# The tanh form of Gelu as one activation out of the accumulators in an adaLN block with top-k routing

## The chip, the cores and the metric

The kernel runs on one core of a Trainium2 chip. The metric is the time of one execution on the device in microseconds (us). The engines are named as the profile names them: PE (TensorE, matmuls; PEld its weight loads), DVE (VectorE), ACT (ScalarE), POOL (GpSimd) and SP (SyncE, which only issues DMAs here).

## The reference

Eight batches of 1024 tokens of 256 channels go through two parts. The first is a masked linear attention with 16 heads, whose output is normed and added. The second is a part over the 127 tokens of each batch that a router scores highest: they are gathered, go through a small attention with RoPE and through an MLP, and are put back in place. The MLP is what the change touches:

```python
def _gelu(x):
    return jax.nn.gelu(x, approximate=True)
...
        x1 = x_sel + o
        x2 = x1 + jax.nn.gelu(rmsnorm(x1, ln2) @ w1) @ w2
        proc = x2 * w_sel[..., None]
        out = jnp.zeros_like(x).at[bidx, sel_idx].set(proc)
        return out + x * (1.0 - sel_mask)[..., None]
```

`w1` is 256x1024 and `w2` is 1024x256. The tanh form of Gelu is 0.5 u (1 + tanh(sqrt(2/pi) (u + 0.044715 u^3))).

## The kernel before

The attention part works on tiles of 128 tokens, one tile a **slot**, 8 slots a batch, 64 slots in all. Each engine has its own program with the same loops: batch 0, then a hardware loop over batches 1 to 6, then batch 7, then a tail. In `slot_work` of each engine stands, in a fixed order written out by hand, that engine's share of slot i: the softmax of q and k of the next slot, the projections, the scores (`scores_a` for two of four head rows, `scores_b` for the rest), the masked scores in `stage` (DVE L1550 and L1565), the running state `Sc` and `Sbd` (POOL), the sums (PE L887 and L895), the normed output `o_n` (DVE L1608), the gated output `og` (POOL L621); and, one slot behind, the tail of the tile before: `tail_1` and `tail_2` on PE, and on DVE two layernorms (L1472 to L1517), whose reciprocal roots POOL computes with a power (`power`, L551; `rstd3`, `rstd4`, and `rstd2` for the tile three slots ahead).

A slot's work on DVE begins with the copy L1530. The first slot of a batch is slot 0.

The part over the selected tokens, `ffn(b, part)`, is cut into about thirty parts. The parts of batch b run during batch b + 1, at **hooks**: each slot has four of them, 4i - 1, 4i, 4i + 1 and 4i + 2, at the same places of the order on all engines, and `PART_AT` says which part runs at which hook. Hooks 0 to 2 of a batch hold no part; hooks 27 to 30 lie in slot 7. The parts of batch 7 have no batch to run beside: they run one after the other at the end of the program.

The parts that the change touches, before it: `w1` (hook 27): PE's matmuls into the banks 6 and 7 of the accumulators, ACT's copy to `g3` and ACT's Square to `g2` (L1254 to L1256). `inner` (28): DVE makes 0.0447 u^2 + 1, scaled, and multiplies by u. `gelu` (29): ACT's Tanh, and DVE's (1 + tanh) u. `gT` and `w2` (30): PE transposes the result into banks 6 and 7 (L1027), ACT copies it to `gT`, PE multiplies by `Wf_2` (L1033), DVE makes `y2` and `yo` (L1784, L1786), and POOL scatters `yo` to the output (`scatter`, L645 to L652). The factor 0.5 lies in `Wf_2`, which `scale_rest` halves once in batch 0.

On PE the expert part shares banks 6 and 7 with the attention part. `settle(b, h)` makes PE wait, at places 4i and 4i + 1, until the last part before it has been read out of the banks; the table `readers` names the semaphore for each part. At hook places 4i + 2 and 4i + 3 PE waits for `u_ready`.

POOL waits, at the end of slot 7, until the scatter of that batch has landed:

```python
                hook(4 * i + 2)
                if i == NT - 1 and not first:
                    pool.wait_ge(pool_const, 1)
                    pool.wait_ge(s["scattered"], b * 16)
```

Table loads of ACT are put in by the compiler, ahead of an activation whose function isn't in the loaded table.

Of the kernel before, what the change touches and what calls it, by code (L numbers as in the profile page):

```python
# [7 lines left out]
ALU = mybir.AluOpType  # L8
ACT = mybir.ActivationFunctionType
# [65 lines left out]
def adaln_kernel(nc, x, in_ln_w, in_ln_b, q_ln_w, q_ln_b, k_ln_w, k_ln_b, out_ln_w, out_ln_b,  # L75
# [4 lines left out]
    DC = D // P  # L80
# [24 lines left out]
    with ctx:  # L105
        def sb(name, shape, dt=F32):
            return ctx.enter_context(nc.sbuf_tensor(name, shape, dt))

        def sem(name):
            return ctx.enter_context(nc.semaphore(name))  # L110
# [5 lines left out]
        ps = ctx.enter_context(nc.psum_tensor("ps", [P, 8, 512], F32))  # L116
# [27 lines left out]
        Wf_2 = sb("Wf_2", [P, FC, D])  # L144
# [127 lines left out]
        foT = sb("foT", [P, DC, P])  # L272
        y1 = sb("y1", [P, D])
        hn2 = sb("hn2", [P, D])
        hn2T = sb("hn2T", [P, DC, P])
        gT = qkfT[:].rearrange("p n g t -> p (n g) t")
# [9 lines left out]
        g2, g3 = bigf[:, 2048:3072], bigf[:, 3072:4096]  # L286
# [55 lines left out]
                 "msel_psum hnT_psum hnT_ready msel_ready ang_ready trig_ready qkv_psum rope_ready vf_ready "  # L342
                 "fT_psum fT_ready s_psum s_used ss_ready se_ready "
                 "a_psum a_used pre_used qk_used y1_ready w2_used pv_psum fo_ready foT_psum foT_ready wo_psum fms2 "
                 "frms2 w1_out hn2_ready hn2T_psum hn2T_ready w1_psum sq_ready inner_ready ftanh_ready g_ready gT_psum "
                 "gT_ready w2_psum yo_ready scattered").split()
        s = {n: sem(n) for n in names}
        dve_links, pool_links, act_links = sem("dve_links"), sem("pool_links"), sem("act_links")
# [1 line left out]
        setup_links = sem("setup_links")  # L350

        DVE_LINKS, POOL_LINKS, ACT_LINKS = 144, 21, 1
        FDVE_LINKS, FPOOL_LINKS = 54, 0

        block = ctx.enter_context(nc.Block())

# [345 lines left out]
        def _(pe):  # L702
# [197 lines left out]
            def ffn(b, part):  # L900
# [129 lines left out]
                if part == "w2":  # L1030
                    pe.wait_ge(s["gT_ready"], b + 1)
                    for c in range(FC):
# [6 lines left out]
                       "mask": "mT_ready", "mask_sel": "msel_ready", "hnT": "hnT_ready", "qkv": "qk_used",  # L1039
                       "rope": "fT_ready", "scores0": "s_used", "scores1": "s_used", "probs0": "a_used",  # L1040
                       "probs1": "a_used", "values": "fo_ready", "foT": "foT_ready", "wo": "y1_ready",
                       "hn2T": "hn2T_ready", "w1": "w1_out", "gT": "gT_ready", "w2": "w2_used"}

            def settle(b, h):

# [44 lines left out]
        def _(act):  # L1090
            link, step, sync, at = counted(act, act_links)
# [108 lines left out]
            def ffn(b, part):  # L1200
                kk = slice(0, K)

                def copy(dst, src, ready, done, func=ACT.Copy):
                    act.wait_ge(ready, b + 1)
                    act.activation(dst, src, func).then_inc(done, 1)  # L1205

                six7 = ps[:, 6:8, :].rearrange("p b (c t) -> p (b c) t", c=4)
                if part == "wbc":
                    copy(w_bc.rearrange("p (c t) -> p c t", t=P), six7, s["wbc_psum"], s["wbc_ready"])
                if part in ("rank0", "rank1"):  # L1210


                    n = int(part[-1])
                    act.wait_ge(s["wbc_ready"], b + 1)
                    for c in ((0,), (1, 2))[n]:
                        flink(act.activation(w_junk, w_bc, ACT.Sign, bias=nwf[:, c:c + 1],  # L1216
                                             accum_out=sgn[:, 0, c:c + 1]))
                        flink(act.activation(w_junk, w_junk, ACT.Square, accum_out=sgn[:, 1, c:c + 1]))  # L1218
                    if n == 1:
                        act.activation(sgn[:, :, 0:3], sgn[:, :, 0:3], ACT.Copy, scale=0.5  # L1220
                                       ).then_inc(s["rank_ready"], 1)
                if part == "mask":
                    copy(mrowT[:, :, 0:K], six7[:, :, 0:K], s["mT_psum"], s["mT_ready"])
                if part == "mask_sel":
                    copy(msel[kk, 0:K], ps[kk, 7, 0:K], s["msel_psum"], s["msel_ready"])
                if part == "hnT":
                    copy(hnT[:, :, 0:K], six7[:, 0:DC, 0:K], s["hnT_psum"], s["hnT_ready"])
                if part == "qkv":
                    act.wait_ge(s["ang_ready"], b + 1)
                    act.activation(trig[kk, :, :], ang[kk, :, :], ACT.Sin).then_inc(s["trig_ready"], 1)  # L1230
                    copy(vf[kk, :, 0:FD], ps[kk, 7, 0:D].rearrange("p (h e) -> p h e", e=FD), s["qkv_psum"],
                         s["vf_ready"])
                if part == "rope":
                    copy(qkfT[:, :, :, 0:K].rearrange("p n g t -> p (n g) t"), six7[:, :, 0:K], s["fT_psum"],
                         s["fT_ready"])
                if part in ("scores0", "scores1"):
                    n = int(part[-1])
                    act.wait_ge(s["ss_ready"], 2 * b + n + 1)
                    for r in (2 * n, 2 * n + 1):
                        for g in range(4):  # L1240
                            ins = act.activation(SE[kk, r, g, 0:K], SS[kk, r, g, 0:K], ACT.Exp,
                                                 bias=smx[kk, r, g:g + 1])
                    ins.then_inc(s["se_ready"], 1)
                if part in ("probs0", "probs1"):
                    n = int(part[-1])
                    act.wait_ge(s["a_psum"], 2 * b + n + 1)
                    act.activation(AT[kk, 2 * n:2 * n + 2, :, 0:K].rearrange("p r g t -> p (r g) t"),
                                   six7[kk, :, 0:K], ACT.Copy).then_inc(s["a_used"], 1)
                if part == "foT":
                    copy(foT[:, :, 0:K], six7[:, 0:DC, 0:K], s["foT_psum"], s["foT_ready"])  # L1250
                if part == "hn2T":
                    copy(hn2T[:, :, 0:K], six7[:, 0:DC, 0:K], s["hn2T_psum"], s["hn2T_ready"])
                if part == "w1":
                    f2 = "p (b n) -> p b n"  # L1254
                    copy(g3[kk, :].rearrange(f2, b=2), ps[kk, 6:8, :], s["w1_psum"], s["w1_out"])
                    copy(g2[kk, :], g3[kk, :], s["w1_out"], s["sq_ready"], ACT.Square)  # L1256
                if part == "gelu":
                    copy(g2[kk, :], g2[kk, :], s["inner_ready"], s["ftanh_ready"], ACT.Tanh)
                if part == "gT":
                    copy(gT[:, :, 0:K], six7[:, :, 0:K], s["gT_psum"], s["gT_ready"])  # L1260

            def batch(b, first, last):
                def hook(h):
                    if not first:
                        for part in hook_parts(h):
                            ffn(b - 1, part)
                for i in range(NT):
                    slot_work(b, i, first, last, hook)
# [25 lines left out]
        def _(dve):  # L1294
            link, step, sync, at = counted(dve, dve_links)
# [81 lines left out]
            def scale_rest(n):  # L1377

                if n < DC:
                    step(dve.tensor_scalar(Wf_qkv[:, n, :], Wf_qkv[:, n, :], ln12[:, 0, n:n + 1], None, ALU.mult))  # L1380
                    step(dve.tensor_scalar(Wf_1[:, n, :], Wf_1[:, n, :], ln12[:, 1, n:n + 1], None, ALU.mult))
                else:
                    step(dve.tensor_scalar(Wf_2[:], Wf_2[:], 0.5, None, ALU.mult))
                sync()

            def aggregate(k, n, ready):
# [10 lines left out]
            def ln_1b():  # L1397
                aggregate(0, 0, var1)
# [120 lines left out]
            def slot_work(b, i, first, last, hook):  # L1519
# [20 lines left out]
                if ahead:  # L1540
                    sync()
                    ln_1b()
                if first and 3 <= i <= 3 + DC:
                    scale_rest(i - 3)
                hook(4 * i)
                gating(t)
# [66 lines left out]
            def ffn(b, part):  # L1613
                kk = slice(0, K)
                fl = flink
# [118 lines left out]
                if part in ("scores0", "scores1"):  # L1734

                    n = int(part[-1])
# [23 lines left out]
                if part == "hn2":  # L1760
                    dve.wait_ge(s["frms2"], b + 1)
                    dve.tensor_scalar(hn2[kk, :], y1[kk, :], frs[kk, 2:3], None, ALU.mult).then_inc(s["hn2_ready"], 1)
                if part == "inner":

                    cg = float(np.sqrt(2.0 / np.pi))
                    dve.wait_ge(s["sq_ready"], b + 1)
                    fl(dve.tensor_scalar(g2[kk, :], g2[kk, :], 0.044715 * cg, cg, ALU.mult, ALU.add))
                    dve.tensor_tensor(g2[kk, :], g2[kk, :], g3[kk, :], ALU.mult).then_inc(s["inner_ready"], 1)  # L1768
                if part == "gelu":
                    dve.wait_ge(s["ftanh_ready"], b + 1)  # L1770
                    dve.scalar_tensor_tensor(g3[kk, :], g2[kk, :], 1.0, g3[kk, :], ALU.add, ALU.mult  # L1771
                                             ).then_inc(s["g_ready"], 1)
                if part == "plain":

                    fl(dve.scalar_tensor_tensor(yo[kk, :], hs[kk, :], ws[kk, 1:2], mod_f[kk, 2, :], ALU.mult,
# [77 lines left out]
PART_AT = {3: ["wf"], 4: ["wbc"], 5: ["rank0"], 6: ["rank1"], 7: ["least"], 8: ["thr"], 9: ["place"], 10: ["index"],  # L1853
           13: ["gathered"], 14: ["norm"], 15: ["hn"], 16: ["hnT"], 17: ["qkv"], 18: ["rope"], 19: ["mask"],
           20: ["mask_sel", "scores0"], 21: ["scores1"], 22: ["probs0"], 23: ["probs1"], 24: ["values"],
           25: ["foT", "plain", "wo", "hn2"], 26: ["hn2T"], 27: ["w1"], 28: ["inner", "with_y1"], 29: ["gelu"],
           30: ["gT", "w2"]}
PARTS = [part for place in sorted(PART_AT) for part in PART_AT[place]]


# [33 lines left out]
```

## Time and profile before

| | us |
|---|---|
| median of 3 runs | 1890.68 (1885.41 to 1907.33) |
| the profiled execution | 1897.12 |
| its span | 1895.4 |
| PE busy | 1613.3 (85%) |
| DVE busy | 1336.2 (70%) |
| POOL busy | 779.0 (41%) |
| ACT busy | 574.2 (30%) |

The busy shares are means over the whole program. In batches 1 to 7, PE's share is nine tenths of every slice; in the last 150 us, where only the expert part of batch 7 is left, it falls to four tenths. All intervals below are counted in us from the start of the span. The granted clock of PE has two levels, 1.00 (2.4 GHz) and 0.50 (1.2 GHz); the mean over the span is 0.857.

### The profile page before, as it was taken

How to read it: one execution, taken by the hardware profiler on the slowest of the kernel's cores; microseconds unless marked ns; L12 is line 12 of the kernel's file. 1: busy time of each engine (PE TensorE's matmuls, PEld its weight loads, DVE VectorE, ACT ScalarE, POOL GpSimd, SP SyncE). 2: the span in 40 equal slices, each digit the busy share in tenths (PEclk: the TensorE clock that was granted, in tenths of full speed). 3: DMA queues.
4: the chain of work that ended last, by engine and by line, in shares of the span. 5: the costliest groups of instructions: out<-in, count | busy, mean ns of one | idle time of the engine just before them, and what ended most of it. 6: DMA issues, size and time to landing. Idle time of an engine off the chain costs nothing. (4 is left out here: it accounts for less than half of the span.)

```text
span 1895.4 us, 40743 instructions
## 1 busy us (share of the span) xinstructions
PE 1613.3 (85%) x15384; PEld 1172.5 (62%) x15384; DVE 1336.2 (70%) x3476; ACT 574.2 (30%) x1060; POOL 779.0 (41%) x991
## 2 busy tenths in 40 slices
PE   3499999998889999998989988899899989898254
PEld 1267766666657666676667666676666766676143
DVE  6578787876886767867787768867787668865321
ACT  3323242431333232332324223232323323232121
POOL 3445545344353435434363344434453442633200
PEclk8699988998898988989789888889898888898555
DMA  6000011101010011100110010100101010100100
GB/s 188 20 13 29 23 41 20 30 18 44 10 35 21 19 35 18 38 18 16 35 35 24 12 41 13 34 19 20 39 16 34 18 34 17 32 13 12 20 11 3
DMA packets 66014, 52.89 MB, mean 28 GB/s; under 512 B 32400, under 2 KB 59680, under 8 KB 65824
## 3 DMA queue, kind: packets, MB, share of 16 engines
q1 hardware_dynamic: 40608, 43.77, 7.5%
q0 software_dynamic: 25216, 6.49, 2.1%
q8 instruction: 131, 2.15, 0.5%
q14 instruction: 59, 0.48, 0.1%
HBM read 32.13 MB, written 17.87 MB: 26 GB/s over the span
## 5 line engine op out<-in xcount | busy, mean ns | idle before, releaser
L551 POOL TENSOR_TENSOR rs<-ve,nhalf 128x1 f32<-128x1 f32 x256 | 155.9, 615 | 758.0 <-DVE ve L1390 707.0
L895 PEld LDWEIGHTS ps<-v_aug,stage 128*128 128x128 f32 x2048 | 271.8, 215 | 0.4
L895 PE MATMUL ps<-v_aug,stage 128*128 128x33 f32 x2048 | 271.7, 294 | 0.0
L739 PE MATMUL ps<-Whl,zT 128*128 128x512 f16 x512 | 210.3, 411 | 10.0 <-ACT zT L1141 10.0
L741 PE MATMUL ps<-Whl,zT 128*128 128x512 f16 x512 | 207.4, 405 | 0.0
L742 PE MATMUL ps<-Whl,zT 128*128 128x512 f16 x512 | 205.0, 400 | 0.0
L1153 ACT ACTIVATE qk_e<-qk_e,w_max 128x512 f32<-128x512 f32 x128 | 92.2, 720 | 352.0 <-DVE qk_e L1436 316.5
L797 PE MATMUL ps<-qkt 32*128 32x128 f32 x2048 | 157.5, 291 | 10.8 <-DVE stage L1550 10.5
L797 PEld LDWEIGHTS ps<-qkt 32*128 32x128 f32 x2048 | 132.2, 193 | 34.9 <-issue 16.5
L789 PE MATMUL ps<-Wo_s,ogT 128*128 128x256 f32 x512 | 142.9, 428 | 0.7 <-ACT ogT L1164 0.7
L1428 DVE TENSOR_REDUCE qk_max<-ps 128x16 f32<-128x512 f32 x128 | 88.0, 688 | 71.7 <-PE ps L749 69.9
L789 PEld LDWEIGHTS ps<-Wo_s,ogT 128*128 128x128 f32 x512 | 104.0, 211 | 20.7 <-ACT ogT L1164 0.9
L1147 ACT ACTIVATE zhl<-z 128x256 f16<-128x256 f32 x64 | 26.7, 417 | 233.4 <-DVE z L1422 233.4
L739 PEld LDWEIGHTS ps<-Whl,zT 128*128 128x128 f16 x512 | 52.6, 103 | 71.4 <-issue 36.6
L742 PEld LDWEIGHTS ps<-Whl,zT 128*128 128x128 f16 x512 | 53.1, 104 | 70.2 <-issue 17.1
L810 PE MATMUL ps<-stage,qk_e 128*32 128x128 f32 x2048 | 94.3, 343 | 0.0
L571 POOL TENSOR_TENSOR qkt<-qkt,dec_q 128x512 f32<-128x512 f32 x64 | 86.3, 1348 | 0.0
L621 POOL TENSOR_TENSOR og<-o_n,gate 128x512 f32<-128x512 f32 x64 | 82.4, 1287 | 5.1 <-DVE o_n L1608 5.1
L1530 DVE COPY qkt<-ps 128x512 f32<-128x512 f32 x64 | 44.2, 690 | 56.8 <-PE ps L817 45.1
L1466 DVE SCALAR_TENSOR_TENSOR gate<-tanh_p,ps 128x512 f32<-128x512 f32 x64 | 43.9, 686 | 54.6 <-ACT tanh_p L1160 53.5
L887 PE MATMUL ps<-Sbd,qkt 128*128 128x132 f32 x512 | 81.6, 306 | 0.0
L810 PEld LDWEIGHTS ps<-stage,qk_e 128*32 128x32 f32 x2048 | 69.8, 137 | 17.8 <-issue 15.2
(317 smaller groups left out, 3430.8 us busy)
## 6 DMA issues: line engine op xcount, KB each, us to landing
xt<-in_L_attn_x_dram SPq DMA_DIRECT2D x64, 128.0 KB, 2.2
out_dram<-ob SPq DMA_DIRECT2D x64, 128.0 KB, 1.7
x_rows<-x SPq DMA_DIRECT2D x64, 128.0 KB, 3.1
mod_b<-mod_rows SPq DMA_DIRECT2D x8, 640.0 KB, 4.7
mod_f<-mod_rows SPq DMA_DIRECT2D x8, 384.0 KB, 5.2
Wf<-in_L_ffn_w_dram SPq DMA_DIRECT2D x2, 1024.0 KB, 10.8
mod_a<-mod_rows SPq DMA_DIRECT2D x8, 256.0 KB, 3.6
big<-in_L_wmod_dram SPq DMA_DIRECT2D x1, 1536.0 KB
```

The lines of the kernel that those rows point to most:

```text
L551: pool.tensor_tensor(dst, src, nhalf[0:dst.shape[0], :], ALU.pow).then_inc(done, 1)
L571: pool.tensor_tensor(qTd, qT, dec_q[:], ALU.mult).then_inc(qd_ready, 1)
L621: pool.tensor_tensor(og[:].rearrange("p (g r e) -> p g r e", g=G, r=4), o_n[:].rearrange("p (g r e) -> p g r e", g=G, r=4), gate[:].rearra ...
L739: pe.matmul(ps[:, bank, :], zT[:, i % 2, 0, c, :], Whl[:, 0, c, nn], start=(first and c == 0), stop=False)
L741: pe.matmul(ps[:, bank, :], zT[:, i % 2, 0, c, :], Whl[:, 1, c, nn], start=False, stop=False)
L742: mm = pe.matmul(ps[:, bank, :], zT[:, i % 2, 1, c, :], Whl[:, 0, c, nn], start=False, stop=(not first and c == DC - 1))
L789: mm = pe.matmul(ps[:, 1, 0:D], ogT[:, c, :], Wo_s[:, c, :], start=(c == 0), stop=(c == EC - 1))
L797: mm = pe.matmul(ps[:, 2 + r % 2, g * P:(g + 1) * P], ksT[q, g, :], qT[q, g, :], start=True, stop=True)
L810: mm = pe.matmul(ps[q, 3, g * P:(g + 1) * P], key_columns(i % 2, slice(0, P), r, g), smear_mix[:, 4 * r + g, :], start=(g == 0), stop=True ...
L895: mm = pe.matmul(ps_sums[:, g // 2, 4 * (g % 2) + r, :], probs[:, r, g, :], v_aug[:, 4 * r + g, :], start=False, stop=True, skip_group_che ...
L1153: act.activation(rows, rows, ACT.Exp, scale=w_max[:, n:n + 1]).then_inc((q_exp, k_exp)[n], 1)
L1428: step(dve.tensor_reduce(qk_max[:, n, :], ps[:, n, :].rearrange("p (h d) -> p h d", d=HD), AX, ALU.max))
```

## The change

The copy out of the accumulators becomes the activation Gelu in its tanh form, and its result goes straight to `g3`. Square, Tanh and the three passes of DVE are gone, with their semaphores, and so is the halving of `Wf_2`. `gT` moves from hook 30 to hook 28 and `w2` from hook 30 to hook 29, on all engines. `inner` and `gelu` no longer exist. POOL's wait for the landed scatter stays where it was.

```diff
@@ -1039,7 +1039,7 @@
-                       "hn2T": "hn2T_ready", "w1": "w1_out", "gT": "gT_ready", "w2": "w2_used"}
+                       "hn2T": "hn2T_ready", "w1": "g_ready", "gT": "gT_ready", "w2": "w2_used"}
@@ -1251,11 +1251,8 @@
                 if part == "w1":
-                    f2 = "p (b n) -> p b n"
-                    copy(g3[kk, :].rearrange(f2, b=2), ps[kk, 6:8, :], s["w1_psum"], s["w1_out"])
-                    copy(g2[kk, :], g3[kk, :], s["w1_out"], s["sq_ready"], ACT.Square)
-                if part == "gelu":
-                    copy(g2[kk, :], g2[kk, :], s["inner_ready"], s["ftanh_ready"], ACT.Tanh)
+                    copy(g3[kk, :].rearrange("p (b n) -> p b n", b=2), ps[kk, 6:8, :], s["w1_psum"], s["g_ready"],
+                         ACT.Gelu_apprx_tanh)
@@ -1379,8 +1376,6 @@
-                else:
-                    step(dve.tensor_scalar(Wf_2[:], Wf_2[:], 0.5, None, ALU.mult))
@@ -1760,16 +1755,6 @@
-                if part == "inner":
-
-                    cg = float(np.sqrt(2.0 / np.pi))
-                    dve.wait_ge(s["sq_ready"], b + 1)
-                    fl(dve.tensor_scalar(g2[kk, :], g2[kk, :], 0.044715 * cg, cg, ALU.mult, ALU.add))
-                    dve.tensor_tensor(g2[kk, :], g2[kk, :], g3[kk, :], ALU.mult).then_inc(s["inner_ready"], 1)
-                if part == "gelu":
-                    dve.wait_ge(s["ftanh_ready"], b + 1)
-                    dve.scalar_tensor_tensor(g3[kk, :], g2[kk, :], 1.0, g3[kk, :], ALU.add, ALU.mult
-                                             ).then_inc(s["g_ready"], 1)
@@ -1853,8 +1838,7 @@
-           25: ["foT", "plain", "wo", "hn2"], 26: ["hn2T"], 27: ["w1"], 28: ["inner", "with_y1"], 29: ["gelu"],
-           30: ["gT", "w2"]}
+           25: ["foT", "plain", "wo", "hn2"], 26: ["hn2T"], 27: ["w1"], 28: ["with_y1", "gT"], 29: ["w2"]}
```

## Rows read from the trace of the kernel before

**Rows 1.** The page: busy us of each engine, share of the span, instructions.

```profile
PE 1613.3 (85%) x15384; PEld 1172.5 (62%) x15384; DVE 1336.2 (70%) x3476; ACT 574.2 (30%) x1060; POOL 779.0 (41%) x991
```

**Rows 2.** PE's waits over the span: us in total, times, longest.

```profile
PE ps L878 <- POOL v_dec L575: 35.4, 13, 4.6
...
PE ps L797 <- DVE stage L1550: 10.5, 10, 1.4
```

**Rows 3.** POOL from batch 1 to 2, timeline: start us, us, instruction [idle before].

```profile
439.16 1.27 POOL L621 TENSOR_TENSOR og<-o_n,gate 128x512 f32<-128x512 f32 x1 [0.74 <-DVE o_n L1608]
441.71 2.65 POOL L651 DMA_INDIRECT out_dram<-yo,idx_o  x1 [1.27 <-DVE yo L1786]
453.54 0.57 POOL L551 TENSOR_TENSOR rs<-ve,nhalf 128x1 f32<-128x1 f32 x1 [9.18 <-DMA out_dram<-yo,idx_o]
...
455.30 0.80 POOL L575 TENSOR_TENSOR v_dec<-v_aug,dec_v 128x264 f32<-128x264 f32 x1
```

**Rows 4.** The scatter's line L651: issue to landing, all eight.

```profile
DMA to landing us min/median/max: 9.9/10.6/11.3
```

**Rows 5.** Slot 0 of batch 2: stretch, its us, busy us by engine, PEclk, DMA.

```profile
440.00:452.70 12.70, 12.70 (x115) 7.61 (x112) 7.78 (x15) 4.83 (x8) 3.08 (x2) 1.00 0.08 16
452.70:456.20 3.50, 0.02 (x1) 0.00 (x0) 2.06 (x2) 0.00 (x0) 2.66 (x4) 0.80 0.00 0
456.20:468.40 12.20, 12.15 (x112) 11.30 (x116) 7.24 (x26) 1.29 (x3) 7.12 (x10) 0.50 0.20 60
```

**Rows 6.** DVE's copy L1530 in slots 0 and 1 of batches 1, 2, 7.

```profile
235.40 0.68 DVE L1530 COPY qkt<-ps 128x512 f32<-128x512 f32 x1
254.18 0.69 DVE L1530 COPY qkt<-ps 128x512 f32<-128x512 f32 x1
442.65 0.69 DVE L1530 COPY qkt<-ps 128x512 f32<-128x512 f32 x1 [1.94 <-issue]
468.89 0.69 DVE L1530 COPY qkt<-ps 128x512 f32<-128x512 f32 x1 [1.94 <-PE ps L817]
1536.21 0.68 DVE L1530 COPY qkt<-ps 128x512 f32<-128x512 f32 x1
1563.73 0.69 DVE L1530 COPY qkt<-ps 128x512 f32<-128x512 f32 x1 [2.15 <-PE ps L817]
```

**Rows 7.** ACT in slot 7 of batch 1: Square, then the keys' Exp.

```profile
414.52 1.06 ACT L1205 ACTIVATE big<-big 127x1024 f32<-127x1024 f32 x1
417.85 0.72 ACT L1153 ACTIVATE qk_e<-qk_e,w_max 128x512 f32<-128x512 f32 x1 [2.27 <-DVE qk_e L1436]
```

**Rows 8.** Table loads: Sin's group (busy us, mean ns, idle); Exp's in the tail.

```profile
L1230 ACT ACT_TABLE_LOAD x8 | 10.3, 1283 | 0.1
...
1829.06 1.28 ACT L1241 ACT_TABLE_LOAD   x1
1834.48 2.44 ACT L1241 ACTIVATE big<-big,smx 127x127 f32<-127x127 f32 x8 [4.14 <-DVE smx L1745]
```

**Rows 9.** PE in slot 7 of batch 1: first scores, `tail_2`, `w2`.

```profile
418.67 1.16 PE L797 MATMUL ps<-qkt 32*128 32x128 f32 x16
...
425.15 1.99 PE L789 MATMUL ps<-Wo_s,ogT 128*128 128x256 f32 x8
...
432.34 3.72 PE L1033 MATMUL ps<-Wf,qkfT 128*127 128x256 f32 x16 [1.10 <-ACT qkfT L1205]
```

**Rows 10.** DVE in slot 7 of batch 1: `rstd3` used, sums, last `w2` step.

```profile
431.50 0.48 DVE L1494 SCALAR_TENSOR_TENSOR x<-t,rs,xb 128x256 f32<-128x256 f32 x1
...
437.89 0.17 DVE L1605 TENSOR_TENSOR den<-den,ps 128x16 f32<-128x16 f32 x1 [1.82 <-PE ps L895]
...
439.44 1.27 DVE L1786 TENSOR_TENSOR yo<-yo,y 127x256 f32<-127x256 f32 x1
```

**Rows 11.** After batch 7: DVE's L1494, and PE's gT transposes.

```profile
1764.13 0.48 DVE L1494 SCALAR_TENSOR_TENSOR x<-t,rs,xb 128x256 f32<-128x256 f32 x1 [7.12 <-POOL rs L551]
...
1872.53 1.96 PE L1027 MATMUL ps<-ident,big 127*128 127x127 f32 x8 [6.61 <-DVE big L1771]
```

More of the change, by code:

```diff
@@ L344, in adaln_kernel @@
                  "a_psum a_used pre_used qk_used y1_ready w2_used pv_psum fo_ready foT_psum foT_ready wo_psum fms2 "
-                 "frms2 w1_out hn2_ready hn2T_psum hn2T_ready w1_psum sq_ready inner_ready ftanh_ready g_ready gT_psum "
+                 "frms2 hn2_ready hn2T_psum hn2T_ready w1_psum g_ready gT_psum "
                  "gT_ready w2_psum yo_ready scattered").split()
@@ L352, in adaln_kernel @@
         DVE_LINKS, POOL_LINKS, ACT_LINKS = 144, 21, 1
-        FDVE_LINKS, FPOOL_LINKS = 54, 0
+        FDVE_LINKS, FPOOL_LINKS = 53, 0
         block = ctx.enter_context(nc.Block())
@@ L1542, in slot_work @@
                     ln_1b()
-                if first and 3 <= i <= 3 + DC:
+                if first and 3 <= i < 3 + DC:
                     scale_rest(i - 3)
```

## The prediction, made before the changed kernel had run

> **What bounds the kernel now.** I read four views, from coarse to fine. The page's busy line [rows 1] says which engine is fullest: PE, 85% of the span, with DVE at 70% and ACT at 30%. Work taken from ACT or DVE therefore pays only where PE, or the end of the program, waits for it. So the second view is the list of PE's waits [rows 2]. Its longest entry isn't the expert part's arithmetic but `v_dec`, a small product of POOL: 35.4 us in 13 waits. Another is `stage` of DVE, ten waits of up to 1.4 us.
>
> The third view is POOL's order of work around the end of a batch [rows 3]. After `og` of slot 7, POOL issues the scatter of the expert rows (L651, 2.65 us), and then does nothing for 9.18 us, until those rows have landed: that is the wait on `scattered` at the end of slot 7 (L629). Only then come the power of `rs`, the decay of q and `v_dec`, for which PE is waiting. The scatter's own entry [rows 4] says that it takes 9.9 to 11.3 us to land. What it costs PE stands in three stretches [rows 5]: PE is busy throughout 440.0 to 452.7 with the granted clock at 1.00 (2.4 GHz), has next to nothing to do for 3.5 us, and then works for 12.2 us, fully busy, at a clock of 0.50 (1.2 GHz). The wait is paid twice, as idle time and as matmuls at the lower level.
>
> The fourth view gives the price: the starts of DVE's copy L1530, one per slot [rows 6]. The first slot of batch 1 follows a batch without an expert part, so nothing is scattered before it: 254.18 - 235.40 = 18.78 us. The first slot of batch 2, which does follow a scatter, takes 468.89 - 442.65 = 26.24 us, that of batch 7 takes 27.52. There are six such slots, 25.2 to 27.5 us, mean 26.15. Their hooks (0 to 2) are empty in every batch, so it is the same work: 26.15 - 18.78 = 7.4 us each.
>
> **The change, part by part.** *ACT.* Per expert part, one pass out of the accumulators stays one pass (copy becomes Gelu); Square and Tanh go, 1.06 us each [rows 7]. Against that stand table loads. The trace has a load of 1.28 us at each of the eight Sins [rows 8] and at the Exp that follows one, and none where Exp, Tanh, Sign, Square and Copy alternate. No row shows whether Gelu shares a table with Exp. Bounds: no load, or one before each of 8 Gelus and one before the next Exp in batches 1 to 6, 14 loads, 18 us of ACT. I take the 14. Does any lie on the path? In slot 7, ACT then does load, Gelu, load where it did copy and Square: +2 x 1.28 - 1.06 = +1.5 us. It was idle for 2.27 us there, waiting for DVE's shifted keys [rows 7], so the loads are covered; without that cover they'd cost up to 1.5 us in each of six batches, 9 us. In the tail the load before an Exp ran at 1829.06 and its Exp began at 1834.48, after 4.14 us of idle time [rows 8]: a load doesn't wait for what its function waits for. So Gelu's load goes behind w1's matmuls and costs nothing. Gelu itself has no row; the nearest is Square over the same 127x1024, 1.06 us, and I take that. At twice that it would add 1 us once, in the tail, where nothing hides it; less than a copy it won't be.
>
> The rule of the Trainium skill that speaks against this change (page "ScalarE: Activation LUTs", sections "What ACT_TABLE_LOAD costs" and "Table sets: the hidden batching unit") is to group functions by table set, since every switch costs about 2.66 us, a load of 1.28 plus a drain of 1.38; it lists the tanh form of Gelu apart from Exp's set. The trace agrees with the 1.28 and shows no drain behind it.
>
> *DVE.* Three passes go (L1767, L1768, L1771). The first two stand before `stage` of the heads 0 to 1 (L1550), the third after that of the others. The setup's pass over `Wf_2` also goes: 2048 columns, once, so by Square's 1.06 us for 1024 between nothing (hidden by PE) and 2 us; PE being the fuller engine, I count nothing.
>
> *Moved: gT from hook 30 to 28, w2 from 30 to 29, on PE, ACT, DVE and POOL.* PE's eight gT transposes (1.1 us) now stand ahead of the first scores. Gelu is long done (ACT was through with Square at 415.6 [rows 7] and is through with Gelu 0.3 later, PE comes there when it used to begin the scores, 418.67 [rows 9]), so they don't wait; they use up the time that PE lost to `stage` [rows 2], which DVE now delivers earlier. The new wait, `gT_ready` ahead of `tail_1`, is for one ACT copy of 1.0 us that runs under 1.1 us of scores: 0.2 us at most. The old wait for that copy, 1.10 us before w2 [rows 9], goes. So PE reaches hook 29 when it used to reach `tail_2`, at 425.15 [rows 9], and does w2's 3.72 us first: `y_psum` comes at about 430.7, not 427.1.
>
> *The scatter* is moved past POOL's powers for `rstd3`, `rstd4`, `rstd2`, past z_low, the store's product and sum, Sbd and `og`. This is the part that can hurt. w2 ends at 425.15 + 3.72 = 428.9, DVE's two small products (0.48 each, as L1494 of the same size [rows 10]) give `yo_ready` at 429.8, the DMA starts up to 1.27 later, as it did [rows 3], so 431.1, and holds POOL for 2.65: 433.7. Behind it waits the power for `rstd3`, 0.57: 434.3. DVE's L1494, which needs it, stood at 431.50 [rows 10]. By `y_psum` alone it would be due after five small steps of DVE, 2.3 us by that same row, at 433.0. So it is 2.8 us late, 1.3 of them by POOL. From there DVE ran to L1605, where it was idle for 1.82 us waiting for PE's sums [rows 10]; PE's sums now come earlier. L1605 goes to 437.89 - 1.82 + 2.8 = 438.9, `o_n` is done 1.2 later at 440.05. The two w2 products that ended at 440.71 [rows 10] are no longer behind it, so with the same 1.94 us of loop overhead [rows 6] the next batch's L1530 starts at 442.0, 0.65 earlier. PE, which has its bias matmul waiting for `o_n`, gets there at about 440.4: it just doesn't stall.
>
> *The landing.* Issued at 431.1, the rows are down by 442.4 at the latest (11.3 [rows 4]). POOL comes to the wait after `og`, at about 441.5. One microsecond is left of 9.18, and POOL has slack: `v_dec` is 2.6 us of work behind it [rows 3], PE wants it at 452. So the slot runs as that of batch 1 did: -7.4.
>
> *The end.* After batch 7, the same landing holds back the last tile's `rstd3`: DVE is idle for 7.12 us before L1494 [rows 11]. That goes, and with it slot 7's waits of PE for `gT` (1.1) and `stage` (1.3), since PE's sums end that slot: 9.5. In the last expert part everything is serial: PE is idle for 6.61 us between w1 and the gT transposes [rows 11]; with one pass of 1.06 and the hand-overs it is 1.1: 5.5.
>
> **Sum.** Six boundaries at 0.65 + 7.4 = 8.05 make 48; the end 9.5 + 5.5 = 15; together 63 us. The profiled execution took 1897.1 us (span 1895.4), 6.4 above the median of the runs, 1890.7. That gives 1834 against the profiled one and 1828 against the median.
>
> **Rivals.** *The wait goes, the low clock doesn't* (15%): some short idle time near the boundary, such as the 1.8 us of loop overhead, brings the clock down as the wait did. Against it: that overhead is there today, and the clock reads 1.00 behind it [rows 5]. Then each boundary gives the wait (3.5 us [rows 5]) and 0.65, 25 in all, with the end 40: 1851.
>
> *POOL becomes the bound of slot 7* (12%): if the scatter holds the powers 2 us longer than computed, PE waits for `o_n`, and by [rows 5] slow matmuls may follow, about 5 us of loss. Each boundary then gives about 1, with the end 21: 1870.
>
> *Table loads on the path* (5%): a load with a drain as the page says, a hold-up of 2 us per batch in six batches: in the terms of this trace, the keys' exponentials late by 4.3 - 2.27 = 2.0 us, 12 in all: 1840. By the Trainium skill's 2.66 us a switch this would be the forecast; the sum above doesn't use it.
>
> *It does not reach the boundary* (6%): POOL is held up by something that I haven't seen and slot 0 stays as it is. Only the end's 5.5 and a few microseconds of slot 7 are left: 1880.
>
> *Slower* (4%): the new wait of PE in slot 7 is real. If Gelu's result came over 1 us after PE's arrival at 418.7 (2.8 us later than computed), PE would stall in all seven slots 7, at about 2 us and 5 us of slow matmuls, +49, and w2's late scatter would still be waited for; less the end's 15: 1925.
>
> **How the numbers follow.** The rest, 58%, is the forecast, 1828. Its own range is 1812 to 1845: at the low end POOL's 1.3 us cost nothing and the short clock dips elsewhere fall well, at the high end the opposite. The range of 8 in 10 takes in the first three rivals, up to 1870. About 1% (19 us) is what a measurement of this kernel can tell from no change, its three runs spread over 22. Faster by more than that (below 1872) are the forecast, the low clock, the loads and half of POOL's case: 0.85; within 1%: 0.11; slower: 0.04.
>
> **What would show each step.** POOL's row after `og` of slot 7: no 9 us of idle time before `rs`. PE's list of waits: `v_dec` down from 35.4 to about 14. L1530 of slots 0 to 1 in batches 2 to 7: about 19 us apart. ACT: 14 table loads more. DVE's L1494 in slot 7 released by POOL, 2 to 3 us late. PE's wait before the last gT transposes: 1.1 us. I'd be wrong if slot 7 grew by more than slot 0 shrinks, or if the clock still read 0.50 in the first slot of each batch.

## The result, and the profile after

| | before | changed |
|---|---|---|
| time, median of 4 runs each, us | 1894.34 (1885.41 to 1907.33) | 1834.85 (1829.47 to 1839.45) |
| ratio to before, 95% interval | | 0.9679 (0.9639 to 0.9718) |
| span of the profiled execution, us | 1895.4 | 1827.7 |
| the six slots 7 of batches 1 to 6, mean us | 27.9 | 28.0 |
| the six slots 0 of batches 2 to 7, mean us | 26.15 | 18.34 |
| from slot 7 of batch 7 to the end, us | 170.6 | 151.2 |

The kernel became 3.2% faster, 59.5 us by the medians. Forecast were 1828 us, and 63 us by the sum. (The slots are measured as in [rows 6], from one copy of `qkt` to the next; what was L1530 is L1525 now.)

The busy line and the clock line of the page, against [rows 1]: ACT does as much as before, PE fills more of a shorter span.

```profile
PE 1583.6 (87%) x15384; PEld 1147.1 (63%) x15384; DVE 1293.8 (71%) x3451; ACT 573.5 (31%) x1058; POOL 769.2 (42%) x991
...
PEclk8699998988979898899989899799988999889556
```

PE's list of waits of the changed kernel, against [rows 2] (us in total, times, longest):

```profile
PE ps L749 <- DVE o_n L1603: 25.9, 10, 3.8
...
PE ps L878 <- POOL v_dec L575: 13.6, 7, 2.5
...
PE ps L831 <- issue: 11.2, 5, 2.4
...
PE ps L797 <- DVE stage L1545: 4.9, 9, 1.1
```

`v_dec` is down from 35.4 us to 13.6 and from 13 waits to 7: the six at the batch boundaries are gone. `stage` is halved. The entry that leads now is `o_n`; it stood at 21.6 us before.

POOL from batch 2 to 3, timeline (start, us, instruction, idle before it), against [rows 3]:

```profile
649.32 2.64 POOL L651 DMA_INDIRECT out_dram<-yo,idx_o  x1 [9.44 <-issue]
651.99 0.58 POOL L551 TENSOR_TENSOR rs<-ve,nhalf 128x1 f32<-128x1 f32 x1
...
659.09 1.27 POOL L621 TENSOR_TENSOR og<-o_n,gate 128x512 f32<-128x512 f32 x1
663.48 0.55 POOL L551 TENSOR_TENSOR rs<-ve,nhalf 128x1 f32<-128x1 f32 x1 [3.12 <-DVE ve L1385]
```

The scatter starts at 649.32, ten microseconds ahead of `og`. Behind `og` no idle time is put down to the DMA: the power at 663.48 waits for DVE. The scatter itself lands in 10.4 to 11.8 us, no faster than in [rows 4]. And the cost of the new order shows too: the power at 651.99 had to let the scatter's 2.64 us pass.

Two slots 0 of the changed kernel (batches 3 and 7), each one stretch with busy us by engine, PEclk and DMA, against [rows 5]:

```profile
660.80:679.10 18.30, 18.30 (x221) 13.18 (x218) 15.07 (x42) 5.38 (x10) 6.65 (x10) 1.00 0.05 15
1491.00:1509.70 18.70, 18.60 (x214) 13.87 (x215) 15.17 (x43) 5.49 (x10) 9.02 (x13) 0.91 0.08 24
```

PE is busy from end to end, but for 0.1 us, and mostly at 2.4 GHz, where before it stood for 3.5 us and then worked 12.2 us at 1.2 GHz.

DVE around slot 7 of batch 2 and in the last tile (timeline), against [rows 6, 10, 11]:

```profile
632.92 0.69 DVE L1525 COPY qkt<-ps 128x512 f32<-128x512 f32 x1 [1.16 <-PE ps L817]
...
652.66 0.48 DVE L1489 SCALAR_TENSOR_TENSOR x<-t,rs,xb 128x256 f32<-128x256 f32 x1 [1.43 <-POOL rs L551]
...
657.64 0.69 DVE L1603 TENSOR_TENSOR o_n<-ps,den 128x512 f32<-128x512 f32 x1
660.75 0.69 DVE L1525 COPY qkt<-ps 128x512 f32<-128x512 f32 x1 [2.42 <-issue]
...
1706.66 0.48 DVE L1489 SCALAR_TENSOR_TENSOR x<-t,rs,xb 128x256 f32<-128x256 f32 x1 [0.33 <-POOL rs L551]
```

The slot took 27.83 us. L1489 comes 19.74 us into it, where L1494 came 17.11 us into slot 7 of batch 1 (431.50 in [rows 10]; that slot began at 414.39): 2.6 us late, 1.43 of them waiting for POOL. After batch 7 the wait of 7.12 us is down to 0.33.

PE in slot 7 of batch 2 and in the last expert part, against [rows 9, 11]:

```profile
639.44 0.66 PE L782 MATMUL ps<-ident,og 128*128 128x128 f32 x4 [0.21 <-ACT qkfT L1205]
...
643.49 3.72 PE L1033 MATMUL ps<-Wf,qkfT 128*127 128x256 f32 x16
647.05 1.89 PE L789 MATMUL ps<-Wo_s,ogT 128*128 128x256 f32 x8
...
650.26 3.66 PE L895 MATMUL ps<-v_aug,stage 128*128 128x33 f32 x32
656.08 1.06 PE L831 MATMUL ps<-ident,qk_e 128*128 128x128 f32 x4 [2.16 <-issue]
...
1808.48 1.09 PE L1027 MATMUL ps<-ident,big 127*128 127x127 f32 x8 [1.11 <-ACT big L1205]
1810.67 3.72 PE L1033 MATMUL ps<-Wf,qkfT 128*127 128x256 f32 x16 [1.11 <-ACT qkfT L1205]
```

The new wait ahead of `tail_1` is 0.21 us, the old ones for gT (1.10 at w2) and for `stage` of the second scores are gone, and the tail's 6.61 us before the gT transposes are 1.11. The last w2 took 3.72 us; before the change it was this row of PE:

```profile
1875.59 6.67 PE L1033 MATMUL ps<-Wf,qkfT 128*127 128x256 f32 x16 [1.11 <-ACT qkfT L1205]
```

ACT of the changed kernel (timeline) in slot 7 of batch 2 and in the tail, against [rows 7, 8]:

```profile
632.13 1.28 ACT L1205 ACT_TABLE_LOAD   x1
633.42 1.03 ACT L1205 ACTIVATE big<-ps 127x1024 f32<-127x1024 f32 x1
634.46 1.28 ACT L1153 ACT_TABLE_LOAD   x1
636.38 0.72 ACT L1153 ACTIVATE qk_e<-qk_e,w_max 128x512 f32<-128x512 f32 x1 [0.63 <-DVE qk_e L1431]
...
1800.96 1.28 ACT L1205 ACT_TABLE_LOAD   x1
1807.40 1.02 ACT L1205 ACTIVATE big<-ps 127x1024 f32<-127x1024 f32 x1 [5.16 <-PE ps L1021]
```

Gelu over 127x1024 takes 1.02 to 1.03 us, as the copy did. It has a load in front and Exp has one behind it, and even so ACT was idle for 0.63 us before the Exp. In the tail the load ran 6.4 us ahead of its Gelu, while w1 was still being computed.

### The profile page after: what moved, and what is told of

It reads as the page before. It is cut to its first block, busy times and chain, and to the rows that moved or that the text cites. A ratio compares the mean times of both kernels' runs of the same rounds, so it can differ in the third digit from the quotient of the medians.

```text
span 1827.7 us, 40716 instructions
## 1 busy us (share of the span) xinstructions
PE 1583.6 (87%) x15384; PEld 1147.1 (63%) x15384; DVE 1293.8 (71%) x3451; ACT 573.5 (31%) x1058; POOL 769.2 (42%) x991
## 4 chain that ended last, share of the span: by engine, by line
PE 44%; DVE 21%; issue 17%; POOL 9%; ACT 6%; DMA 2%; SPq 1%; DVEq 0%; POOLq 0%; ACTq 0%
PE ps L895 7%; PE ps L739 4%; PE ps L741 3%; PE ps L742 3%; PE ps L789 3%; PE ps L797 3%; POOL rs L551 3%; PE ps L810 2%; PE ps L887 2%; PE ps L1021 2%; DVE big L1619 2%; DVE stage L1560 2%; DVE qk_max L1423 2%; PE ps L782 1%; PE ps L998 1%
## 5 line engine op out<-in xcount | busy, mean ns | idle before, releaser
L895 PE MATMUL ps<-v_aug,stage 128*128 128x33 f32 x2048 | 262.1, 288 | 0.0
L895 PEld LDWEIGHTS ps<-v_aug,stage 128*128 128x128 f32 x2048 | 261.4, 209 | 0.0
L789 PE MATMUL ps<-Wo_s,ogT 128*128 128x256 f32 x512 | 133.3, 406 | 0.7 <-ACT ogT L1164 0.7
L789 PEld LDWEIGHTS ps<-Wo_s,ogT 128*128 128x128 f32 x512 | 98.8, 200 | 18.5 <-ACT ogT L1164 1.1
L739 PEld LDWEIGHTS ps<-Whl,zT 128*128 128x128 f16 x512 | 52.7, 103 | 74.0 <-issue 40.6
L742 PEld LDWEIGHTS ps<-Whl,zT 128*128 128x128 f16 x512 | 53.5, 105 | 71.8 <-issue 20.0
L810 PE MATMUL ps<-stage,qk_e 128*32 128x128 f32 x2048 | 96.0, 347 | 0.0
L1525 DVE COPY qkt<-ps 128x512 f32<-128x512 f32 x64 | 44.2, 690 | 56.1 <-PE ps L817 37.5
L810 PEld LDWEIGHTS ps<-stage,qk_e 128*32 128x32 f32 x2048 | 70.3, 138 | 18.6 <-issue 15.6
L741 PEld LDWEIGHTS ps<-Whl,zT 128*128 128x128 f16 x512 | 53.1, 104 | 44.9 <-issue 10.3
```

The lines of the kernel that those rows point to most:

```text
L739: pe.matmul(ps[:, bank, :], zT[:, i % 2, 0, c, :], Whl[:, 0, c, nn], start=(first and c == 0), stop=False)
L741: pe.matmul(ps[:, bank, :], zT[:, i % 2, 0, c, :], Whl[:, 1, c, nn], start=False, stop=False)
L742: mm = pe.matmul(ps[:, bank, :], zT[:, i % 2, 1, c, :], Whl[:, 0, c, nn], start=False, stop=(not first and c == DC - 1))
L789: mm = pe.matmul(ps[:, 1, 0:D], ogT[:, c, :], Wo_s[:, c, :], start=(c == 0), stop=(c == EC - 1))
L810: mm = pe.matmul(ps[q, 3, g * P:(g + 1) * P], key_columns(i % 2, slice(0, P), r, g), smear_mix[:, 4 * r + g, :], start=(g == 0), stop=True ...
L895: mm = pe.matmul(ps_sums[:, g // 2, 4 * (g % 2) + r, :], probs[:, r, g, :], v_aug[:, 4 * r + g, :], start=False, stop=True, skip_group_che ...
```

## The experiments

The account so far leaves four questions: is the gain Gelu's, or that of moving things behind it; do the table loads cost anything; is the low clock in slot 0 made by the wait; and what does putting w2 and its scatter one hook earlier cost in slot 7. All ratios below are to the kernel before on the same chip, and slots are means of the six.

### Gelu alone, and the wait alone

e1 is the changed kernel with the old places of the last parts:

```diff
-            25: ["foT", "plain", "wo", "hn2"], 26: ["hn2T"], 27: ["w1"], 28: ["with_y1", "gT"], 29: ["w2"]}
+            25: ["foT", "plain", "wo", "hn2"], 26: ["hn2T"], 27: ["w1"], 28: ["with_y1"], 30: ["gT", "w2"]}
```

> The changed kernel with gT and w2 back at hook 30: the new activation alone, nothing moved. Theory (the gain is POOL's wait for the landed scatter and the low clock behind it): that wait stays, L1530 of slots 0 to 1 stays 25 to 27 us apart in batches 2 to 7, and only the last expert part gives something, 5.5 us of passes and about 4 us of matmuls at the higher clock: 1884 us, ratio 0.995. Rival (the gain is that ACT and DVE have fewer passes): nearly all of the gain is here, 1835 to 1845 us, ratio 0.97.

e2 is the kernel before with the wait for landing taken from the end of POOL's slot 7 and given to DVE at its part "index" (hook 10 of the next batch), the first instruction that writes what the scatter still reads. The semaphore starts one DMA up, so that the count is never zero.

```diff
@@ POOL, end of slot 7
-                if i == NT - 1 and not first:
-                    pool.wait_ge(pool_const, 1)
-                    pool.wait_ge(s["scattered"], b * 16)
@@ DVE, part "index"
                     dve.wait_ge(s["idx_psum"], b + 1)
+                    dve.wait_ge(s["scattered"], (b + 1) * 16)
@@ POOL, setup
+            pool.dma_start(pos_i[:], pos_rows[0:P, :]).then_inc(s["scattered"], 16)
```

> The kernel before with all its passes of ACT and DVE and gT, w2 at hook 30; only the wait for the landed scatter is taken from POOL (end of slot 7) and given to DVE ahead of the next index step (hook 10 of the next batch), where the rows have long landed. Theory: slot 0 of batches 2 to 7 falls from 26.2 to about 19 us and the wait of 7.1 us ahead of the last tile goes: 1894 - 45 - 7 = 1842 us, ratio 0.973, with no dip of the granted clock in slot 0. Rival (fewer passes): no change, 1894 us. If only the idle time came back and the low clock stayed: about 1865 us.

| | ratio | slot 7 | slot 0 | span |
|---|---|---|---|---|
| e1, Gelu in the old order | 0.9887 (0.983 to 0.9945) | 28.1 | 24.5 | 1879.8 |
| e2, the wait moved, the arithmetic as before | 0.9773 (0.9724 to 0.9822) | 29.05 | 18.9 | 1847.5 |

The function by itself is worth 1.1%, the wait by itself 2.3%. e1 came out 6 us below its expectation (1877.5 us for 1884): the end (from slot 7 of batch 7 on) gave 12.7 us where 9.5 were expected, and its slots 0 fell too, by 1.6 us each. These slots 0 also answer the question of the clock, because they don't all have the same wait: those in which PE waited 1.9 and 1.6 us for `v_dec` took 22.0 and 21.5 us, the four with waits of 3.1 to 4.2 us took 24.7 to 27.1. Here are the slots 0 of its batches 2 and 3, stretches and then the waits in each:

```profile
450.40:472.30 21.90, 20.04 (x220) 13.80 (x219) 16.23 (x41) 5.49 (x10) 8.56 (x11) 0.89 0.06 14
665.30:691.10 25.80, 22.70 (x215) 18.08 (x213) 16.38 (x42) 5.49 (x10) 11.93 (x14) 0.74 0.14 41
```

```profile
PE ps L878 <- POOL v_dec L575: 1.9, 1, 1.9
...
PE ps L878 <- POOL v_dec L575: 3.1, 1, 3.1
```

1.2 us more of waiting made 3.9 us more of slot: the rest is the clock, 0.74 instead of 0.89. In e2 slot 0 fell as expected, but the time came out 10 us above the expectation and slots 7 1.2 us longer. The traces place this. In the slots 7 of the kernel before, the granted clock was 1.00 from end to end. In e2 it fell to 0.50 about 11 us into the slots 7 of batches 1, 2, 3 and 5, and these took 29.8 to 30.1 us (batch 1 at a mean clock of 0.91); without that dip those of batches 4 and 6 took 28.4 and 26.2, as before (28.2 and 26.2). What PE waited for ahead of the dip, 1.27 us for `stage`, is the same in all; why the clock fell in four slots and not in two, the traces don't show.

### w2 and its scatter back at hook 30

```diff
-            25: ["foT", "plain", "wo", "hn2"], 26: ["hn2T"], 27: ["w1"], 28: ["with_y1", "gT"], 29: ["w2"]}
+            25: ["foT", "plain", "wo", "hn2"], 26: ["hn2T"], 27: ["w1"], 28: ["with_y1", "gT"], 30: ["w2"]}
```

> The changed kernel with w2, and so the scatter, back at hook 30, gT left at 28. Theory: the scatter is issued at the end of slot 7 again, the landing wait and the low clock come back: 1880 us, ratio 0.992, a few us below the run that moves nothing back because PE no longer waits 1.1 us for gT in seven slots 7. Rival (gT's move or the fewer passes carry the gain): 1835 to 1845 us.

0.9762 (0.971 to 0.9814), 1853.5 us: well under the expectation of 1880. Slot 7 fell to 25.6 us, below both kernels, and slot 0 stayed at 24.2. DVE of e3 around slot 7 of batch 1, then POOL:

```profile
417.04 0.69 DVE L1525 COPY qkt<-ps 128x512 f32<-128x512 f32 x1 [1.16 <-PE ps L817]
...
432.15 0.48 DVE L1489 SCALAR_TENSOR_TENSOR x<-t,rs,xb 128x256 f32<-128x256 f32 x1
438.66 0.69 DVE L1603 TENSOR_TENSOR o_n<-ps,den 128x512 f32<-128x512 f32 x1
...
442.92 0.69 DVE L1525 COPY qkt<-ps 128x512 f32<-128x512 f32 x1 [1.94 <-issue]
```

```profile
441.98 2.65 POOL L651 DMA_INDIRECT out_dram<-yo,idx_o  x1 [1.27 <-DVE yo L1771]
453.54 0.57 POOL L551 TENSOR_TENSOR rs<-ve,nhalf 128x1 f32<-128x1 f32 x1 [8.90 <-DMA out_dram<-yo,idx_o]
```

With the scatter behind `og` again, its landing is waited for again (8.90 us). But gT alone, moved under the first scores, takes both of PE's waits out of slot 7 (1.10 for gT, 1.27 for `stage`): 2.3 us each against the kernel before, 2.6 against e1, from which only gT's place differs. In the changed kernel this gain is there too, and is paid back: its L1489 comes 19.74 us into the slot, e3's 15.11. So what it costs to have w2 and the scatter early is about 2.4 us per batch (28.0 - 25.6), hidden in the total by gT's gain.

### No table loads

```diff
-                         ACT.Gelu_apprx_tanh)
+                         ACT.Tanh)
```

Tanh needs no table of its own beside Exp's here; the expert MLP isn't the reference's with it.

> The changed kernel with Tanh in place of Gelu, so that the result isn't the MLP's, but ACT needs no other table: 14 loads of 1.28 us are gone. Theory: the loads are covered (ACT idles before and after them), 0 to 2 us against the changed kernel, 1833 us, ratio 0.968. Rival (a load with its drain lies on the path in slot 7): 6 to 12 us less, 1823 to 1829 us.

0.9669 (0.9619 to 0.972), 1831.7 us, span 1825.9. The groups of loads, of the changed kernel and then of e4 (count, busy us, mean ns, idle):

```profile
L1153 ACT ACT_TABLE_LOAD x13 | 16.7, 1283 | 0.2
...
L1230 ACT ACT_TABLE_LOAD x8 | 10.3, 1283 | 0.1
...
L1205 ACT ACT_TABLE_LOAD x8 | 10.3, 1283 | 0.1
```

```profile
L1230 ACT ACT_TABLE_LOAD x8 | 10.3, 1283 | 0.1
...
L1153 ACT ACT_TABLE_LOAD x7 | 9.0, 1283 | 0.1
```

14 loads and 18 us of ACT less, and the time can't be told from the changed kernel's (0.9679). The two ratios have intervals of 0.4 to 0.5% to either side, so the times alone would leave room for several us. The slots say more. Twelve of the 14 loads lie in pairs at the start of the six slots 7, and these took 27.97 us in e4 and 28.00 in the changed kernel; the end, with the other two, took 151.8 and 151.2. The hold-up of 2 us a batch that the rival has isn't there.

### The landing wait taken out of the changed kernel, and the scatter put last

e5 is the changed kernel with e2's edit of the wait. e6 is e5 with w2's matmuls left at hook 29 and only POOL's scatter moved behind the powers, z_low and `og`:

```diff
@@ POOL
-                if part == "w2":
+                if part == "put":
@@ PART_AT, on top of e5
+            30: ["put"]
```

> The changed kernel with the wait for the landed scatter also taken from POOL and given to DVE ahead of the next index step. Theory: in the changed kernel the rows have landed when POOL comes to that wait, so nothing is left to gain: 0 to 2 us against the changed kernel, 1834 us, ratio 0.968. If some of the wait were still there: 5 us or more less.

> As the run before it, with POOL's scatter alone moved back to hook 30, behind its powers, z_low and og, while w2 stays at hook 29 on PE, ACT and DVE. Theory: the scatter held rstd3 back by 1.4 us in six slots 7, which now goes: 7 to 9 us less than the changed kernel, 1826 us, ratio 0.964. If the hold-up of rstd3 isn't on the path: no change.

e7 has both w2 and the scatter at hook 30: e5 with e3's line of PART_AT. e8 is e7 with two of the three gathers of the expert rows, which stand in a row at hook 10, issued at hook 12:

```diff
-            13: ["gathered"], 14: ["norm"],
+            12: ["more_rows"], 13: ["gathered"], 14: ["norm"],
```

> w2 and the scatter at hook 30 on all engines, gT at hook 28, the wait for the landed rows with DVE. Slot 7 should be as in the run with w2 back (25.9 us) and slot 0 as in the changed kernel (18.3): 44.2 a pair, where the changed kernel has 46.3: 12 us less than it, 1822 us, ratio 0.962. If slot 7 is set by something else than y_psum and rstd3 behind w2: 1834 us.

> As the run before it, and of the three gathers that POOL issues in a row at hook 10 (8.4 us) the two that are needed late, positions and mask rows, are issued at hook 12, behind v_dec of slot 3. Theory: the same mechanism as at the boundary, smaller: PE's waits of 1.6 to 4.1 us for v_dec in seven slots 3 and the low clock behind them go: 2 to 5 us a batch, 14 to 35 in all, 1797 us (1787 to 1808), ratio 0.949. Rival: the two gathers now hold back frs and rstd3 in slot 3, and it is a swap: 1822 us.

| | ratio | median us | slot 7 | slot 0 | span |
|---|---|---|---|---|---|
| e5, wait moved | 0.9675 (0.9621 to 0.973) | 1830.3 | 28.0 | 18.3 | 1823.4 |
| e6, and scatter last | 0.9588 (0.9538 to 0.9638) | 1813.7 | 26.2 | 19.4 | 1811.4 |
| e7, and w2 last | 0.9565 (0.9509 to 0.9621) | 1810.2 | 25.6 | 19.2 | 1808.6 |
| e8, and gathers split | 0.9531 (0.9464 to 0.9598) | 1806.6 | 25.6 | 19.2 | 1800.7 |

e5 says that nothing of the landing was left to win in the changed kernel. e6 says that the scatter's 2.64 us of POOL ahead of the power for `rstd3` were on the path: slot 7 fell by 1.8 us, slot 0 rose by 1.1, together 0.7 a boundary, 4 us. In POOL of e6 the scatter (now the last work of slot 7 of batch 2) is followed by the first power of batch 3, which waits for DVE for 1.24 us and isn't held up by landing:

```profile
652.66 2.65 POOL L647 DMA_INDIRECT out_dram<-yo,idx_o  x1 [0.20 <-issue]
656.55 0.57 POOL L552 TENSOR_TENSOR rs<-ve,nhalf 128x1 f32<-128x1 f32 x1 [1.24 <-DVE ve L1381]
```

Its span is 12 us under e5's, of which slots 0 and 7 and the tail (2.7) give 7; the other 5 lie in slots that no edit here touches and that move by up to 6 us either way with the granted clock. e7 takes another 0.8 off the two slots; by their times e6 and e7 can't be told apart. Both came out 12 us under their expectations (1826 and 1822 us). How late the parts of slot 7 come, in us from its start, read from single slots as above:

| | `rstd3` used (L1489) | `o_n` | next slot |
|---|---|---|---|
| before, batch 1 | 17.11 | 24.00 | 28.26 |
| changed, batch 2 | 19.74 | 24.72 | 27.83 |
| e6, batch 2 | 18.36 | 23.34 | 26.71 |
| e7, batch 2 | 15.13 | 21.62 | 25.90 |

Of the 4.6 us by which the changed kernel's `rstd3` is behind e7's, 1.4 are thus the scatter's on POOL (19.74 - 18.36) and 3.2 w2's matmuls ahead of the sum that `rstd3` comes from (18.36 - 15.13). Slot 7 follows the chain over `o_n`, not PE's matmuls.

In e8 the remaining waits for `v_dec` went, and came back under another name. PE's waits of e7, then of e8:

```profile
PE ps L745 <- DVE o_n L1599: 26.5, 10, 3.8
...
PE ps L874 <- POOL v_dec L576: 12.5, 7, 2.6
```

```profile
PE ps L750 <- DVE o_n L1604: 34.7, 15, 3.8
```

Slot 3 got 1.3 us shorter and slot 4 0.9 longer. e8 and e7 can't be told apart by their intervals. e8's 1806.6 us lie inside the range of its theory (1787 to 1808), but only because e7, for which 1822 had been expected, came out at 1810: between the two runs 14 to 35 us were expected and the medians differ by 3.6. The waits that PE keeps under other names are what the rival, a swap, had said.

### The two versions side by side, and POOL held up by other work

Five rounds on one chip: the changed kernel again (e9), e7's version again (e10), and e11, the changed kernel with eight products of POOL on a tile that nobody reads, ahead of its wait for landing:

```diff
+                    for _ in range(8):
+                        link(pool.tensor_tensor(hold[:], dec_q[:], dec_q[:], ALU.mult))
                     pool.wait_ge(pool_const, 1)
                     pool.wait_ge(s["scattered"], b * 16)
```

> The changed kernel itself, on the same chip as the two runs beside it, so that they can be compared without another chip between them: ratio 0.968 to the kernel before.

> The version with w2 and the scatter at hook 30, gT at hook 28 and the wait for the landed rows with DVE: ratio 0.957 to the kernel before, 20 us less than the changed kernel.

> The changed kernel, with eight useless products on POOL (1.27 us each, 10 in all) after og of each slot 7 from batch 1 on: POOL is late into slot 0 as it was in the kernel before, with no landing to wait for. Theory (a late POOL, whatever makes it late, costs PE a wait and then the low clock): v_dec at about 673, PE's wait in slot 0 about 2.4 us, the slot at 21 to 26 us in place of 18.3, longer by more than the wait itself where the clock falls; with 3 us at the last tile 25 to 45 us over the changed kernel. Rival (it was the landing, its traffic or its queue): no more than 15 us over it, the waits alone.

| | ratio | median us | slot 7 | slot 0 |
|---|---|---|---|---|
| e9, changed | 0.9694 (0.9661 to 0.9727) | 1837.4 | 28.0 | 18.3 |
| e10, e7's version | 0.957 (0.9543 to 0.9596) | 1814.6 | 25.5 | 19.0 |
| e11, POOL held | 0.9745 (0.9716 to 0.9773) | 1847.1 | 27.95 | 21.0 |

e10 beats both kernels: 4.3% under the one before, 1.2% under the changed one (1814.6 / 1837.4), 23 us where 20 were expected. Slots 7, slots 0 and the end give 15 of the 24 us between the two spans; the other 9 lie in other slots and aren't explained.

e11 cost 10 us, not the 25 to 45 expected. By its time alone it lies in the band of the rival (it was the landing; no more than 15 us), so it takes the slots to say more. In POOL (batch 2 to 3) the hold is 8.86 us, and the power follows it directly, with no wait for a DMA:

```profile
662.21 8.86 POOL L631 TENSOR_TENSOR hold<-dec_q 128x512 f32<-128x512 f32 x8
671.68 0.55 POOL L552 TENSOR_TENSOR rs<-ve,nhalf 128x1 f32<-128x1 f32 x1 [0.60 <-POOL hold L631]
```

Its slots 0 of batches 3 and 7, stretches:

```profile
662.60:682.90 20.30, 18.61 (x221) 13.23 (x221) 16.35 (x42) 5.38 (x10) 14.78 (x18) 1.00 0.05 15
1499.50:1525.60 26.10, 22.02 (x214) 17.39 (x215) 16.49 (x43) 5.60 (x10) 20.61 (x24) 0.80 0.12 41
```

In five of the six, PE waited 1.1 to 1.7 us for `v_dec` and the slot took 19.2 to 20.7 us, at a mean clock of 0.89 to 1.00. There the slot grew by about the wait, as the rival has it; for `v_dec` 2.4 us of wait had been expected. In the sixth the wait was 4.0 us, the clock 0.80, the slot 26.1: the picture of the kernel before, though the scatter had landed at 1501.1, before the hold began. So a late POOL can bring the low clock without a landing to wait for, but this is one slot. That it isn't the landing's traffic or queue is shown better from the other side: in e2 the scatter of batch 1 was issued at 449.0 and landed at 459.9, in the middle of slot 0 (449.9 to 470.3), nobody waited for it, and the clock was 0.97; in all six of e2's slots 0 it was 0.92 to 1.00.

How long PE must stand for the clock to fall isn't one number. Two slots 0 with the same wait of 1.86 us for `v_dec` came out differently: that of batch 2 of e1, shown above, at 0.89 and 21.9 us, that of batch 4 of e3 at 0.77 and 24.9:

```profile
869.30:894.30 25.00, 23.14 (x219) 17.41 (x218) 16.50 (x42) 5.60 (x10) 11.92 (x14) 0.77 0.10 28
```

## Why the prediction was right, and where it missed

**The path, right.** The 67.7 us of span went where the steps put them: the six slots 0 gave 156.9 - 110.1 = 46.8 (forecast 44), the end 170.6 - 151.2 = 19.4 (forecast 15). Slots 7 took 0.8 back, and the rest, 2.3, lies in other slots, where single ones moved by up to 5 us either way: slot 6 of batch 1 took 34.2 us for 29.2 with the same waits, at a mean clock of 0.80 for 0.94.

**The landing, right.** The scatter moved 10 us ahead of `og`, POOL doesn't wait, `v_dec` costs PE 13.6 us (forecast about 14). e2 gets nearly the same fall of slot 0 (to 18.9 us) with the old arithmetic, e5 shows that nothing is left of it.

**Paid twice, right.** The mean wait at the six boundaries before was 3.36 us, and slot 0 fell by 7.8: the other 4.4 us a boundary, 27 in all, go with the lower clock (0.74 to 0.76 before, 0.91 to 1.00 after). Over the boundaries of the kernel before, e1, e3 and e11, waits for `v_dec` of 2.0 to 4.6 us went with a mean clock of 0.74 to 0.81, and waits of 1.1 to 1.9 us with 0.89 to 1.00, except the one of e3 at 0.77. The rival in which the wait goes and the low clock stays is refuted for slot 0: the clock reads 0.91 to 1.00 in all six, though the loop's idle time is longer than before (PE 2.16 us for 1.83). At the end of slot 7 it came true in small, as told below.

**The loads, right, and the rival refuted.** All 14 came, of 1.28 us, and without them (e4) slot 7 and the end took the same time. By the Trainium skill (page "ScalarE: Activation LUTs", section "What ACT_TABLE_LOAD costs") a switch is 1.28 of load and 1.38 of drain; the load agrees, and behind it the first ACTIVATE began after 0.01 us (633.42 after 632.13 + 1.28), so this trace has no drain to pay. The prediction says of the page that it lists the tanh form apart from Exp's set. What the page's table of sets has is the tanh form as separate from Gelu's own set, `gelu_and_others`; that it needs another table than Exp is what the 14 loads show.

**Slot 7, the term that missed.** Forecast was a gain of 0.65 us, measured +0.1 (28.0 for 27.9): 4.7 us over the six. The steps inside it held, read in batch 2: `rstd3` used 2.6 us late (forecast 2.8), 1.43 of it POOL's (1.3), `o_n` done 25.41 us into the slot (forecast 25.66). What failed is "with the same 1.94 us of loop overhead". The six slots are not alike. Before, they took 28.3, 28.2, 28.2, 28.2, 28.1 and 26.2 us, in the changed kernel 29.4, 27.8, 28.1, 27.8, 29.5 and 25.3. Four gained 0.1 to 0.9, those of batches 1 and 5 lost 1.2 and 1.4, and e9 has the same two long ones (29.4 each). Between `o_n` and the next copy DVE had been idle for 1.8 to 1.9 us at the end of batches 1 to 5. Now it is 2.4 to 2.7 us in three of them, and over 4 in the two long ones. Slot 7 of batch 1, its start and its end:

```profile
419.76 0.69 DVE L1525 COPY qkt<-ps 128x512 f32<-128x512 f32 x1 [4.53 <-PE ps L817]
...
449.20 0.69 DVE L1525 COPY qkt<-ps 128x512 f32<-128x512 f32 x1 [4.19 <-issue]
```

Why DVE stands longer there isn't shown. PE too changed at this edge: it had finished the slot's matmuls, stood for 2.16 us in batch 2 (1.83 after slot 7 of batch 1 before) and then did its first matmuls, L831 and L810, in 1.06 and 1.94 us, where they took 0.63 and 1.08. The granted clock is 0.50 there, at the end of all five slots 7 that the loop closes, and it was 1.00 throughout the slots 7 before. I had PE stay busy up to the boundary; it gets there early, because the late `o_n` holds DVE back and not PE. I had also written off gT's move as using up lost time: e3 shows it is worth 2.3 us, and that moving w2 and the scatter gives all of this away again.

**The end, mis-sized by 4.4 us.** `o_n` and `rstd3` of the last tile gave 3.6 + 5.6 = 9.2 where the forecast was 2.4 + 7.1 = 9.5, so the sum held by two misses that cancel; the wait before the gT transposes gave 5.5 (forecast 5.5). Not in the sum: the last w2 ran in 3.72 us instead of 6.67, 3 us, the gT transposes in 1.09 instead of 1.96, 0.9, and the parts between are about 1 shorter. I counted the tail's waits as idle time alone and left out, there, the second payment which I had counted in slot 0. The granted clock behind the short waits, changed kernel:

```profile
1806.00:1816.00 10.00, 6.17 (x27) 4.05 (x25) 0.85 (x2) 2.04 (x2) 0.00 (x0) 0.98 0.00 0
```

**The rivals that were half right.** POOL as the bound of slot 7 was given 12% for a loss of 5 us. A hold-up of 1.4 us exists and costs (e6), but gT's gain pays for it. The new wait of PE that would have made the kernel slower is 0.21 us.

**What stays open.** Why the clock dips in slots 7 of e2, why DVE stands over 4 us at the end of batches 1 and 5 of the changed kernel, why one wait of 1.86 us brought the low clock and another didn't, and in which of the other slots the clock dips fall: they move the whole by 5 to 9 us between kernels that differ elsewhere.

## What to carry to other kernels

Ask of a wait for a transfer whether it stands at the first instruction that really needs it: here the same wait cost 2.3% at the end of a batch and nothing at hook 10 of the next, where DVE has no idle time put down to the scatter, and with it moved, w2 and its scatter are better left last (e7, e10). Count a stall of TensorE twice where the rows show slow matmuls behind it, once as idle time and once as those matmuls, and do so in a serial tail as well; in this kernel that was so behind every wait of 2.0 us or more in slot 0 and behind one of 1.86. When an edit moves several things together, price each by itself: here gT's move gained 2.3 us a batch in slot 7, and that of w2 and the scatter lost the same there.

## What the runs showed of the hardware that I had not expected

- The cost of a stall is not in proportion to it. Waits for `v_dec` of 1.1 to 1.9 us left slot 0 at 19.2 to 22.0 us, waits of 2.0 us and more at 24.7 to 27.5, and one of 1.86 us (e3, batch 4) at 24.9.
- A serial tail can keep TensorE at 2.4 GHz: with gaps of 1.1 us the last w2 took 3.72 us, behind a gap of 6.61 us it took 6.67.
- Gelu straight from the accumulators costs what a copy costs, 1.02 to 1.03 us for 127x1024, and its table load runs ahead of the wait for its input by as much as 6.4 us.
